# Graph attention's one-hot matrices, first half of a step: from one VectorE comparison to nine ScalarE activations

## The chip, the cores and the metric

One core of a Trainium2 chip runs one program. The metric is the device time of one execution in microseconds (us), start to end. Engines are named as in the profile: PE is TensorE's matmuls, PEld its weight loads, DVE is VectorE, ACT is ScalarE, POOL is GpSimd, SP is SyncE. Each engine works through its own instructions in order, and the engines wait for one another on semaphores.

## The reference, cut to what matters

The model works on 3125 nodes of 256 features and 50000 edges, which come sorted by destination. Four parts follow one another, each added to x: two graph convolutions, a mixture of experts, graph attention, and a routed feed-forward part. Only graph attention is touched:

```
q = (x @ Wq + bq).reshape(n, HEADS, D);  k, v likewise     # 8 heads of 32
logits  = einsum('ehd,ehd->eh', q[dst], k[src]) / sqrt(32)
seg_max = segment_max(logits, dst)
expv    = exp(logits - seg_max[dst])
denom   = segment_sum(expv, dst)
agg     = segment_sum(expv / denom[dst] * v[src], dst)
```

## The kernel before, in words

The edges are laid out in 416 slots of up to 128 edges each, so that all destinations of a slot lie in one block of 128 nodes. What a slot sends is called a message. Attention's loop takes U = 16 slots in a step, so there are STEPS = 26 steps. It is software-pipelined: in round i of 28 (`for i in range(STEPS + 2)`), the engines make the logits of step i, the running maxima, weights and first eight sums of step c = i - 1, and the last eight sums of step e = i - 2. The order on every engine is written out by hand.

- **POOL** (L1809) gathers the key and value rows of one slot with one indirect DMA each, into a ring of KV = 38 buffers in `early`, `late` and `X`. Before gather g it waits for the message that frees the buffer (`msg_set`).
- **PE, fetch(i, j)** (L1843) multiplies the turned one-hots `oht` of two slots with the three bf16 parts of Q, six matmuls into a bank of `pq`. It waits for `oht_set`, and reads two positions into registers behind that wait.
- **PE, sum_up(c, lo, hi)** is two lines per slot: L1864 blanks four columns of the running sum `pm`, and L1866 adds `oh[:, k, :]` times the slot's message. For slot s it waits for `corrected` (at k = 0), for `oh_ready` (the one-hots of its half), for `taken` at s - 1, and for the message. At k = 0 and k = 8 it first reads sixteen positions into registers.
- **ACT, take** (L1936) copies a running sum of 264 numbers out of `pm` into `total`, once per slot. Between its takes ACT has five kinds of small work per step: `ends` (L1949), `factor` (L1956, an Exp), `grow` (L1961), `wx` (L1967, an Exp) and `LT` (L1973).
- **DVE** (`step(i)`) has per step eight products `qk` (L1988) and their sums `L` (L1997), eight messages (L2025), the segmented scans over `MT` (L2039, L2045, L2086, L2093) with the crossing between slots (L2055 to L2083), `less` (L2101), the next `oht` (L2006), the correction of the running sum (L2111), and the one-hots `oh` (L2012).

`oh` is [128 edges, 16 slots, 128 destinations] in f32: 1.0 where the destination's number within its block, `dl`, equals the lane's number. `one_hots(c, half)` makes eight slots of it in one TENSOR_TENSOR with is_equal, and both of its inputs, `lane` and `dl`, lie in SBUF. Half 0 is called after `multiply(i, 4)`, half 1 at the end of the round. A half may be written when PE has summed the same half of the step before (`product`).

DVE's order around the first half, and what follows it up to the next round:

```
multiply(i, 4); one_hots(c, 0); scan L2093; reduce(i, 4); message(e, 14, 16)
multiply(i, 5); less L2101; reduce(i, 5); turned_one_hots(i + 1) L2006; correction L2111
message(c, 0, 2); multiply(i, 6); ... ; message(c, 6, 8); one_hots(c, 1)
next round: multiply(i + 1, 0); wait for lt_set; scan L2039
```

PE's order over the same stretch: p_grow (L1899, L1900), fetch(i, 6), sum_up(e, 13, 14), turn of MT (L1907, waits for that scan and for `grow`), fetch(i, 7), sum_up(e, 14, 16), fetch(i + 1, 0) (waits for L2006), sum_up(c, 0, 2), fetch(i + 1, 1), sum_up(c, 2, 5), turn of L (L1917), fetch(i + 1, 2), sum_up(c, 5, 8). ACT copies what L1917 made (L1973), and DVE's scan L2039 waits for that.

Of the kernel before, what the change touches and what calls it, by code (L numbers as in the profile page):

```python
# [6 lines left out]
P = 128  # L7
# [3 lines left out]
ALU = mybir.AluOpType  # L11
ACT = mybir.ActivationFunctionType
# [5 lines left out]
U = 16  # L18
# [19 lines left out]
def wait_count(eng, sem, value):  # L38

    if isinstance(value, int) and value <= 0:  # L40
        return
    eng.wait_ge(sem, value)


def gnn_program(nc, a, out):
# [17 lines left out]
    STEPS = SLOTS // U  # L63
# [23 lines left out]
    with ExitStack() as top:  # L87
# [7 lines left out]
        def sem(name):  # L95
            in_use.append(nc.alloc_semaphore(name=name))
            return in_use[-1]
# [8 lines left out]
        def keep(name, shape, dt=F32):  # L106
            return top.enter_context(nc.sbuf_tensor(name, shape, dt))
# [17 lines left out]
        ones = keep("ones", [P, P])  # L125
        lane = keep("lane", [P, P])
# [10 lines left out]
        scale = keep("scale", [P, BLOCKS])  # L137
# [204 lines left out]
        with ExitStack() as ph:  # L342
            def banks(flat):
# [43 lines left out]
            on = cut([TH, 2, CS], BF16)  # L387
# [16 lines left out]
            dl = cut([P, SLOTS])  # L404
# [45 lines left out]
            staged, z_turned, zt_set, product, taken = (  # L450
                sem("h1_staged"), sem("h1_turned"), sem("h1_zt"), sem("h1_product"), sem("h1_taken"))
# [690 lines left out]
        with ExitStack() as ph:  # L1142
# [9 lines left out]
            bias = sb("m_bias", [P, EXP])  # L1152
# [23 lines left out]
            if True:  # L1176
# [90 lines left out]
                with ExitStack() as ph2:  # L1267
                    po = [ph2.enter_context(nc.psum_tensor(f"h2_po{k}", [P, 512], F32)) for k in range(4)]
                    product, taken = sem("h2_product"), sem("h2_taken")
# [403 lines left out]
        with ExitStack() as sum_ph:  # L1673
# [7 lines left out]
            dl = qsb("dl", [P, SLOTS])  # L1681
# [59 lines left out]
            with ExitStack() as ph:  # L1741
# [8 lines left out]
                for room, size in zip(carves, (EARLY, LATE, BLOCKS * D)):  # L1750
# [4 lines left out]
                oh = sb("a_oh", [P, U, P])  # L1755
# [32 lines left out]
                brk_in = [sem(f"a_brk_in{half}") for half in range(2)]  # L1788
                (row_in, oht_set, q_set, multiplied, reduced, lt_turned, lt_set, scanned, spread, ends_set, ends_in,
                 cross_chain, cross_set, starts_in, start_chain, mt_set, mt_turned, grown_set, factor_set, at_first_set,  # L1790
                 factors, grow_set, corrected, less_set, weight_set, oh_ready, msg_set, product, taken,
                 cleared, blank_set) = (sem(f"a_{n}") for n in (
                     "row_in", "oht_set", "q_set", "multiplied", "reduced", "lt_turned", "lt_set", "scanned", "spread",
                     "ends_set", "ends_in", "cross_chain", "cross_set", "starts_in", "start_chain", "mt_set", "mt_turned",
                     "grown_set", "factor_set", "at_first_set", "factors", "grow_set", "corrected", "less_set",
                     "weight_set", "oh_ready", "msg_set", "product", "taken", "cleared", "blank_set"))
                block = ph.enter_context(nc.Block())
                reason = "a slot's block is below BLOCKS"

# [31 lines left out]
                def _(pe):  # L1831
# [19 lines left out]
                    def sum_up(c, lo, hi):  # L1851
                        if not 0 <= c < STEPS:
                            return
                        for k in range(lo, hi):
                            s = U * c + k
                            if k % 8 == 0:
                                banks["at"] = load_at(1, s, 8, PE_ONLY, 3 * BANK)
                                banks["ahead"] = load_at(2, s, 8, PE_ONLY, 3 * BANK)
                            if k == 0:
                                pe.wait_ge(corrected, c + 1)  # L1860
                            pe.wait_ge(oh_ready, 2 * c + 1 + k // (U // 2))
                            wait_count(pe, taken, s - 1)
                            pe.wait_ge(msg_set, s // 2 + 1)
                            nc.tensor.matmul(pm[:, VW:][:, bass.ds(banks["ahead"][k % 8], 4)], identb[:, :], none[:, 0:4], start=True,  # L1864
                                             stop=False, skip_group_check=True)
                            nc.tensor.matmul(pm[:, bass.ds(banks["at"][k % 8], VW)], oh[:, k, :], msg[:, s % MSGS, :], start=False,  # L1866
                                             stop=False, skip_group_check=True).then_inc(product, 1)
# [8 lines left out]
                    for i in range(STEPS + 2):  # L1876
                        c, e = i - 1, i - 2
                        on = 0 <= c < STEPS
# [43 lines left out]
                @block.scalar  # L1922
                def _(act):
                    banks = {}

                    def take(c, lo, hi):
                        if not 0 <= c < STEPS:
                            return
                        for k in range(lo, hi):
                            s = U * c + k  # L1930
                            if k % 8 == 0:
                                banks["of"] = load_at(3, s, 8, ACT_ONLY, 3 * BANK)
                                banks["to"] = load_at(4, s, 8, ACT_ONLY, (BLOCKS - 1) * VW)
                            wait_count(act, product, s)
                            wait_count(act, taken, s)
                            nc.scalar.activation(total[:, bass.ds(banks["to"][k % 8], VW)],  # L1936
                                                 pm[:, bass.ds(banks["of"][k % 8], VW)], ACT.Copy).then_inc(taken, 1)

                    act.wait_ge(blank_set, 1)
                    act.wait_ge(cleared, 9)  # L1940
                    for i in range(STEPS + 2):
                        c, e = i - 1, i - 2
                        on = 0 <= c < STEPS
                        take(e, 8, 9)
                        if on:
                            act.wait_ge(spread, c + 1)
                            wait_count(act, ends_in, c)
                            for n, at in enumerate((0, P - 1)):
                                nc.scalar.activation(ends[:, n, :], of_slot[:, :], ACT.Copy, scale=MT[:, at:at + 1])\  # L1949
                                    .then_inc(ends_set, 1)  # L1950
                        take(e, 9, 11)
                        take(e, 11, 12)
                        if on:
                            act.wait_ge(grown_set, c + 1)
                            wait_count(act, at_first_set, c)
                            nc.scalar.activation(factor[:, :], grown[:, :], ACT.Exp, scale=SCALE).then_inc(factor_set, 1)  # L1956
                        take(e, 12, 13)
                        if on:
                            act.wait_ge(factors, c + 1)
                            wait_count(act, corrected, c)  # L1960
                            nc.scalar.activation(grow[:, :], p_grow, ACT.Copy).then_inc(grow_set, 1)  # L1961
                        take(e, 13, 14)
                        take(e, 14, 16)
                        if on:
                            act.wait_ge(less_set, c + 1)
                            wait_count(act, msg_set, PR * c)
                            nc.scalar.activation(wx[:, :, :], less[:, :, :], ACT.Exp, scale=SCALE).then_inc(weight_set, 1)  # L1967
                            take(c, 0, 2)
                            take(c, 2, 4)
                        if i < STEPS:  # L1970
                            act.wait_ge(lt_turned, i + 1)
                            wait_count(act, scanned, i)
                            nc.scalar.activation(LT[:, :], pl, ACT.Copy).then_inc(lt_set, 1)  # L1973
                        if on:
                            take(c, 4, 6)
                            take(c, 6, 8)

                @block.vector
                def _(dve):
# [26 lines left out]
                        nc.vector.tensor_scalar(oht[:, i % 2, :, :], dlrow[:, :, :], number[:, 0:1], None, ALU.is_equal)\  # L2006
                            .then_inc(oht_set, 1)

                    def one_hots(c, half):
                        wait_count(dve, product, U * (c - 1) + U // 2 * (half + 1))  # L2010
                        at = slice(U // 2 * half, U // 2 * (half + 1))
                        nc.vector.tensor_tensor(oh[:, at, :], lane[:, :].unsqueeze(1).broadcast_to([P, U // 2, P]),  # L2012
                                                dl[:, U * c + U // 2 * half:U * c + U // 2 * (half + 1)].unsqueeze(2)
                                                .broadcast_to([P, U // 2, P]), ALU.is_equal).then_inc(oh_ready, 1)

                    def message(c, lo, hi):
                        if not 0 <= c < STEPS:
# [12 lines left out]
                    def step(i):  # L2030
                        c, e = i - 1, i - 2
                        on = 0 <= c < STEPS
                        half = c % 2
# [53 lines left out]
                                .then_inc(start_chain, 1)  # L2087
                        multiply(i, 4)
                        if on:
                            one_hots(c, 0)  # L2090
                        if on:
                            dve.wait_ge(start_chain, 3 * c + 3)
                            nc.vector.tensor_tensor_scan(MT[:, ::-1], brk[:, half, P:0:-1], MT[:, ::-1], starts[:, 1:2], ALU.add,  # L2093
                                                         ALU.max).then_inc(mt_set, 1)
# [11 lines left out]
                        if on:  # L2106
                            at = load_at(1, U * c, 1, DVE_ONLY, 3 * BANK)[0]
# [11 lines left out]
                        reduce(i, 7)  # L2119
                        message(c, 6, 8)  # L2120
                        if on:
                            one_hots(c, 1)

                    nc.vector.memset(none[:, :], 0.0).then_inc(cleared, 1)
                    nc.vector.memset(share8[:, :], 1.0 / HEADS).then_inc(cleared, 1)
# [364 lines left out]
```

## Time and profile before

| what | value |
| --- | --- |
| median of 3 runs | 2105.16 us (2103.08 to 2109.51) |
| the profiled execution, its own time | 2104.1 us |
| its span | 2102.5 us |
| attention's loop | from 1138.1 us (first gather) to 1761.7 us (last take) |
| busy over the span | PE 76%, DVE 63%, POOL 36%, ACT 31% |

A row of a timeline begins with start and duration in us, then engine, line and operation; brackets give how long the engine had been idle before it and what ended that. Rows of groups give busy time and mean, then idle time and its releasers. "issue" is a wait for nothing that the profile shows. Starts count more than ends, since the records of neighbouring instructions on an engine overlap a little.

### The profile page before, as it was taken

The numbers are of one execution on the slowest core, as the hardware profiler recorded it, in microseconds if no ns is written. First come the engines' busy times: TensorE is split into PE (matmuls) and PEld (weight loads), VectorE is DVE, ScalarE is ACT, GpSimd is POOL, SyncE is SP. The second block draws the span as 40 slices with busy tenths as digits, with TensorE's granted clock in tenths as the row PEclk, the third lists the DMA queues.
The fourth block names the chain that finished last, engine by engine and source line by source line (L and its number), as shares of the span: only waits on it lengthen the run. The fifth ranks groups of instructions, "written<-read, shape, count | busy, mean of one in ns | idle before, by whom it ended". The sixth has DMA issues, their size and how long they took to land. (4 is left out here: it accounts for less than half of the span.)

```text
span 2102.5 us, 37018 instructions
## 1 busy us (share of the span) xinstructions
PE 1602.6 (76%) x9101; PEld 1165.2 (55%) x9102; DVE 1318.9 (63%) x2759; ACT 659.0 (31%) x1613; POOL 746.7 (36%) x786
## 2 busy tenths in 40 slices
PE   4499999699880299991096788888888886309998
PEld 3366777466570166661085455555555554309887
DVE  8797666322262022224476888999899994885943
ACT  4555555400041122220021232333223333446332
POOL 7200000030005411115402777777777770573000
PEclk9699999899865599996598799999999998756999
DMA  5345321165711211212424777777777763000001
GB/s 150 37 157 193 125 112 69 47 233 189 269 60 61 80 65 62 65 62 70 139 76 143 224 221 208 210 219 210 205 211 217 212 191 113 0 1 33 0 0 61
DMA packets 117345, 262.89 MB, mean 125 GB/s; under 512 B 23998, under 2 KB 67251, under 8 KB 116795
## 3 DMA queue, kind: packets, MB, share of 16 engines
q0 software_dynamic: 41856, 133.37, 22.1%
q1 hardware_dynamic: 66703, 119.38, 16.9%
q10 hardware_dynamic: 8652, 8.43, 1.3%
q8 instruction: 75, 1.23, 0.2%
q14 instruction: 59, 0.48, 0.1%
HBM read 198.02 MB, written 63.49 MB: 124 GB/s over the span
## 5 line engine op out<-in xcount | busy, mean ns | idle before, releaser
L1866 PE MATMUL a_pm<-a_msg,a_oh 128*128 128x264 f32 x832 | 282.9, 454 | 0.1
L1809 POOL DMA_INDIRECT early<-kv_d,src_i x198 | 222.3, 1123 | 167.9 <-POOLq L1733 107.8
L1936 ACT ACTIVATE a_total<-a_pm x416 | 162.4, 390 | 358.7 <-PE a_pm L1866 318.8
L1843 PE MATMUL a_pq<-a_Q,a_oht 128*128 x1248 | 202.3, 296 | 43.6 <-DVE a_oht L2006 23.7
L1843 PEld LDWEIGHTS a_pq<-a_Q,a_oht 128*128 128x128 bf16 x1248 | 124.3, 101 | 132.9 <-issue 100.8
L311 PE MATMUL b_pc<-G,X 128*128 128x384 bf16 x925 | 196.4, 326 | 0.0
L582 ACT ACTIVATE X<-b_pb 128x400 bf16<-128x400 f32 x296 | 148.6, 504 | 116.0 <-PE b_pb L922 115.6
L754 DVE TENSOR_TENSOR early<-iota_k,slot_key 128x1600 bf16<-128x1600 bf16 x148 | 146.6, 990 | 54.7 <-PE b_pb L922 54.5
L922 PE MATMUL b_pb<-early,oh_b 128*128 128x200 bf16 x1184 | 155.8, 253 | 16.3 <-DVE early L754 11.2
L1809 POOL DMA_INDIRECT X<-kv_d,src_i x130 | 145.2, 1117 | 39.6 <-issue 39.0
L1866 PEld LDWEIGHTS a_pm<-a_msg,a_oh 128*128 128x128 f32 x832 | 133.4, 202 | 31.2 <-issue 5.8
L1585 DVE TENSOR_TENSOR m_hid<-m_ph,m_b 128x512 f32<-128x512 f32 x56 | 38.7, 692 | 171.9 <-PE m_ph L1514 171.9
L922 PEld LDWEIGHTS b_pb<-early,oh_b 128*128 x1184 | 110.0, 98 | 60.0 <-issue 25.7
L1997 DVE TENSOR_REDUCE a_L<-a_qk 128x16 f32<-128x512 f32 x208 | 139.7, 672 | 2.0
L311 PE MATMUL e_pc<-G3b,c_ring 128*128 128x384 bf16 x825 | 139.5, 326 | 0.0
L1203 POOL MEMSET X<- 128x512 f32 x1 | 0.5, 525 | 353.5 <-PE e_pc L311 353.5
L1864 PE MATMUL a_pm<-a_none,identb 128*128 128x4 bf16 x416 | 72.4, 174 | 54.4 <-issue 28.0
L311 PEld LDWEIGHTS e_pc<-G3b,c_ring 128*128 128x128 bf16 x825 | 80.8, 98 | 49.5
L1809 POOL DMA_INDIRECT late<-kv_d,src_i x88 | 97.5, 1107 | 26.8 <-issue 26.5
L1514 PE MATMUL m_ph<-m_w,m_zt 128*128 x224 | 106.7, 599 | 0.1
L1529 PE MATMUL m_py<-m_w,m_ht 128*128 x448 | 106.0, 380 | 0.8 <-ACT m_ht L1566 0.8
L1497 POOL DMA_DIRECT2D y_d<-m_y x56 | 30.3, 541 | 214.1 <-DVE m_y L1591 194.4
(402 smaller groups left out, 3147.3 us busy)
## 6 DMA issues: line engine op xcount, KB each, us to landing
cg_d<-X SPq DMA_DIRECT2D x33, 800.0 KB, 3.3
c_ring<-cg_d SPq DMA_DIRECT2D x33, 800.0 KB, 4.4
a_dlrow<-dlr_d SPq DMA_DIRECT2D x26, 512.0 KB
m_w<-in_L_ffn_W SPq DMA_DIRECT2D x16, 512.0 KB, 9.8
zs_d<-zero SPq DMA_DIRECT2D x7, 1024.0 KB, 6.4
m_zin<-zs_d SPq DMA_DIRECT2D x56, 128.0 KB, 2.1
y_d<-m_y POOLq DMA_DIRECT2D x56, 128.0 KB, 2.0
kv_d<-a_kv SPq DMA_DIRECT2D x26, 260.0 KB, 2.0
```

The lines of the kernel that those rows point to most:

```text
L311: last = nc.tensor.matmul(pc[n % 2][:, 0:PARTS * HID], counts[:, a_, :], G3[:, a_, :], start=(a_ == 0), stop=(a_ == SB - 1))
L582: nc.scalar.activation(c_held[:, j % HELD, :, lo:lo + NPB * W].rearrange("p a (s w) -> p s a w", w=W), pb[n % 4][:, 0:NPB * KEYS].rearrang ...
L754: nc.vector.tensor_tensor(key_ring[:, u % 4, :, :].rearrange("p n (c d) -> p n c d", d=2), iota_k[:, :].rearrange("p (c d) -> p c d", d=2) ...
L922: last = nc.tensor.matmul(pb[n % 4][:, s * KEYS:(s + 1) * KEYS], oh_b[:, h * P:][:, bass.ds(at[k], P)], key_ring[:, u % 4, 2 * k + h, :], ...
L1514: last = nc.tensor.matmul(phid[k][:, :], zt[:, k, c, :], w1[:, bass.ds(at + c * EH, EH)], start=(c == 0), stop=(c == KC - 1))
L1529: last = nc.tensor.matmul(py[k][:, 0:D], ht[:, k, c, :], w2[:, bass.ds(at + c * D, D)], start=(c == 0), stop=(c == HC - 1))
L1809: pool.indirect_dma_start(kvr[g % KV // 2][:, g % 2, :], None, kv_d[:, :], bass.IndirectOffsetOnAxis(ap=src_i[:, g:g + 1], axis=0))\
L1843: done = nc.tensor.matmul(pq[p % PQ][:, k, :], oht[:, i % 2, 2 * j + k, :], q_rows[:, m * D:][:, bass.ds(where[k], D)], start=(k == 0 and ...
L1864: nc.tensor.matmul(pm[:, VW:][:, bass.ds(banks["ahead"][k % 8], 4)], identb[:, :], none[:, 0:4], start=True, stop=False, skip_group_check= ...
L1866: nc.tensor.matmul(pm[:, bass.ds(banks["at"][k % 8], VW)], oh[:, k, :], msg[:, s % MSGS, :], start=False, stop=False, skip_group_check=Tru ...
L1936: nc.scalar.activation(total[:, bass.ds(banks["to"][k % 8], VW)], pm[:, bass.ds(banks["of"][k % 8], VW)], ACT.Copy).then_inc(taken, 1)
L1997: nc.vector.tensor_reduce(L[:, i % 2, 2 * j:2 * j + 2, :], qk[:, p % 2, :, :].rearrange("p k (n d) -> p k n d", d=HD), AX.X, ALU.add)\
```

## The change

ScalarE makes the one-hots of the first eight slots of a step, in two parts. For each slot `apart` computes |dl - lane| over 128 x 128 numbers, with `dl` as a bias per partition: eight activations, in pairs behind the takes of slots 9, 10, 12 and 13 of step e. Then one activation over 128 x 1024, `Relu(1 - x)` in place, makes them 1 or 0; it stands behind the take of slot 14. VectorE keeps the comparison of the last eight slots. A semaphore `apart_set` orders ScalarE's two parts, and `oh_ready` is split in two (`oh_ready` for the first half, `oh_rear` for the second).

```diff
 # PE, sum_up
-pe.wait_ge(oh_ready, 2 * c + 1 + k // (U // 2))
+pe.wait_ge(oh_ready if k < U // 2 else oh_rear, c + 1)
 # ACT
+def apart(c, lo, hi):
+    if not 0 <= c < STEPS:
+        return
+    wait_count(act, product, U * (c - 1) + U // 2)
+    for k in range(lo, hi):
+        nc.scalar.activation(oh[:, k, :], lane[:, :], ACT.Abs, scale=-1.0,
+                             bias=dl[:, U * c + k:U * c + k + 1]).then_inc(apart_set, 1)
+def one_hots(c):
+    if not 0 <= c < STEPS:
+        return
+    act.wait_ge(apart_set, U // 2 * (c + 1))
+    part = oh[:, 0:U // 2, :]
+    nc.scalar.activation(part, part, ACT.Relu, scale=-1.0, bias=ones[:, 0:1]).then_inc(oh_ready, 1)
...
-take(e, 9, 11)
+take(e, 9, 10)
+apart(c, 0, 2)
+take(e, 10, 11)
+apart(c, 2, 4)
 take(e, 11, 12)
...
 take(e, 12, 13)
+apart(c, 4, 6)
...
 take(e, 13, 14)
-take(e, 14, 16)
+apart(c, 6, 8)
+take(e, 14, 15)
+one_hots(c)
+take(e, 15, 16)
 # DVE
-def one_hots(c, half):
-    wait_count(dve, product, U * (c - 1) + U // 2 * (half + 1))
-    at = slice(U // 2 * half, U // 2 * (half + 1))
+def one_hots(c):
+    wait_count(dve, product, U * c)
+    at = slice(U // 2, U)
...
 multiply(i, 4)
-if on:
-    one_hots(c, 0)
...
 message(c, 6, 8)
 if on:
-    one_hots(c, 1)
+    one_hots(c)
```

## Rows read from the trace of the kernel before

**Rows 1.** Busy us by stretch: length, then PE, PEld, DVE, ACT, POOL; PEclk, DMA, GB/s.
```profile
1337.06:1359.34 22.28, 18.95 (x110) 12.40 (x110) 20.96 (x44) 7.15 (x22) 17.41 (x17) 1.00 0.77 215
1359.34:1382.93 23.59, 20.02 (x108) 13.06 (x108) 20.96 (x43) 7.09 (x22) 18.71 (x17) 0.93 0.74 209
1220.34:1727.43 507.09, 430.19 (x2377) 283.65 (x2376) 462.17 (x925) 158.05 (x485) 399.20 (x355) 0.96 0.75 212
```

**Rows 2.** Waits from 1200 to 1740 us: waiter, releaser, total us, times, longest.
```profile
DVE a_MT L2039 <- ACT a_LT L1973: 26.9, 23, 3.0
PE a_pq L1843 <- DVE a_oht L2006: 19.1, 23, 0.9
```

**Rows 3.** Timeline of one round, DVE, PE and ACT, from 1405 to 1424 us.
```profile
1405.12 1.20 DVE L2012 TENSOR_TENSOR a_oh<-lane,dl 128x1024 f32<-128x1024 f32 x1
...
1406.79 0.46 PE L1907 MATMUL a_pb<-ident,a_MT 128*128 128x128 f32 x2
...
1409.14 0.69 PE L1866 MATMUL a_pm<-a_msg,a_oh 128*128 128x264 f32 x2
1409.22 0.73 DVE L2006 TENSOR_SCALAR a_oht<-a_dlrow,number 128x2048 bf16<-128x2048 bf16 x1
1409.41 0.39 ACT L1936 ACTIVATE a_total<-a_pm  x1 [1.93 <-PE a_pm L1866]
...
1410.04 0.44 DVE L2111 TENSOR_TENSOR a_pm<-a_pm,a_grow 128x264 f32 x1
...
1410.68 1.06 PE L1843 MATMUL a_pq<-a_Q,a_oht 128*128 x6 [0.85 <-DVE a_oht L2006]
...
1413.10 0.18 PE L1864 MATMUL a_pm<-a_none,identb 128*128 128x4 bf16 x1 [1.36 <-DVE a_msg L2025]
...
1417.17 0.38 PE L1917 MATMUL a_pb<-ident,a_L 128*128 128x128 f32 x2
...
1417.90 0.42 DVE L2039 TENSOR_TENSOR_SCAN a_MT<-a_brk,a_LT 128x128 f32<-128x128 f32 x1 [0.67 <-ACT a_LT L1973]
...
1423.39 0.39 ACT L1936 ACTIVATE a_total<-a_pm  x1 [1.37 <-PE a_pm L1866]
```

**Rows 4.** Timeline of PE and DVE around a drop of the granted clock.
```profile
1364.91 0.91 PE L1843 MATMUL a_pq<-a_Q,a_oht 128*128 x6 [0.81 <-DVE a_oht L2006]
1367.22 0.17 PE L1864 MATMUL a_pm<-a_none,identb 128*128 128x4 bf16 x1 [1.41 <-issue]
...
1370.24 1.23 PE L1866 MATMUL a_pm<-a_msg,a_oh 128*128 128x264 f32 x2
...
1373.17 0.42 DVE L2039 TENSOR_TENSOR_SCAN a_MT<-a_brk,a_LT 128x128 f32<-128x128 f32 x1 [1.72 <-ACT a_LT L1973]
```

**Rows 5.** ScalarE's groups over the run that are nearest to the new activations.
```profile
L1094 ACT ACTIVATE qkv_stage<-X,shift,scale 128x256 f32 (+1 forms) x26 | 15.3, 591 | 13.5 <-PEq L1692 13.5
L1213 ACT ACTIVATE early<-early,dinv 128x128 f32<-128x128 f32 x25 | 7.8, 386 | 14.1 <-DVE early L1249 14.1
L1566 ACT ACTIVATE m_ht<-m_pht 128x512 f32<-128x512 f32 x56 | 33.4, 597 | 106.1 <-PE m_pht L1522 106.1
L1561 ACT ACTIVATE m_zt<-m_pz 128x256 f32<-128x256 f32 x56 | 21.5, 384 | 89.9 <-PE m_pz L1507 89.9
```

**Rows 6.** What POOL's idle time ahead of its gathers ended with: total us, times.
```profile
  issue: 125.0, 410
...
  DVE a_msg L2025: 1.5, 5
```

**Rows 7.** Timeline: two gathers behind one another, and the comparison that meets the second.
```profile
1414.18 0.95 POOL L1809 DMA_INDIRECT early<-kv_d,src_i  x1 [0.30 <-issue]
1415.40 1.22 DVE L2012 TENSOR_TENSOR a_oh<-lane,dl 128x1024 f32<-128x1024 f32 x1
1415.43 2.01 POOL L1809 DMA_INDIRECT early<-kv_d,src_i  x1 [0.30 <-issue]
```

**Rows 8.** ScalarE's table load ahead of an Exp, from the groups by line.
```profile
L1418 ACT ACT_TABLE_LOAD x1 | 1.3, 1283 | 1.8 <-PEq L1012 1.8
```

More of the change, by code:

```diff
@@ L1790, in gnn_program @@
                  cross_chain, cross_set, starts_in, start_chain, mt_set, mt_turned, grown_set, factor_set, at_first_set,
-                 factors, grow_set, corrected, less_set, weight_set, oh_ready, msg_set, product, taken,
+                 factors, grow_set, corrected, less_set, weight_set, apart_set, oh_ready, oh_rear, msg_set, product, taken,
                  cleared, blank_set) = (sem(f"a_{n}") for n in (
@@ L1795, in gnn_program @@
                      "grown_set", "factor_set", "at_first_set", "factors", "grow_set", "corrected", "less_set",
-                     "weight_set", "oh_ready", "msg_set", "product", "taken", "cleared", "blank_set"))
+                     "weight_set", "apart_set", "oh_ready", "oh_rear", "msg_set", "product", "taken", "cleared", "blank_set"))
                 block = ph.enter_context(nc.Block())
@@ L2007, in turned_one_hots @@
                             .then_inc(oht_set, 1)
-                    def one_hots(c, half):
-                        wait_count(dve, product, U * (c - 1) + U // 2 * (half + 1))
-                        at = slice(U // 2 * half, U // 2 * (half + 1))
+                    def one_hots(c):
+                        wait_count(dve, product, U * c)
+                        at = slice(U // 2, U)
                         nc.vector.tensor_tensor(oh[:, at, :], lane[:, :].unsqueeze(1).broadcast_to([P, U // 2, P]),
-                                                dl[:, U * c + U // 2 * half:U * c + U // 2 * (half + 1)].unsqueeze(2)
-                                                .broadcast_to([P, U // 2, P]), ALU.is_equal).then_inc(oh_ready, 1)
+                                                dl[:, U * c + U // 2:U * c + U].unsqueeze(2).broadcast_to([P, U // 2, P]),
+                                                ALU.is_equal).then_inc(oh_rear, 1)
                     def message(c, lo, hi):
```

## The prediction, made before the changed kernel ran

> **What bounds the kernel now.** I first read busy time by stretch [rows 1]. Over 22 rounds of attention's loop DVE is busy 462.17 of 507.09 us (91%), PE 85%, POOL 79%, ACT 31%. A round lasts 507.09/22 = 23.05 us, and is one of two kinds: 22.3 us with the granted clock at 1.00, or 23.6 us at 0.93. DVE's work is the same in both (20.96), so DVE's share alone does not set the pace.
>
> Second, the waits [rows 2]. Two of them form a loop. DVE's scan L2039 waits for ACT's copy of what PE turned in L1917 (26.9 us in 23 rounds). And PE's first fetch for the next round waits for DVE's L2006 (19.1 us in 23 rounds, 0.83 each). PE's idle 1.41 of "issue" at L1864 [rows 4] stands where sixteen positions are read into registers.
>
> Third, one round [rows 3]. PE ends the products of step e with the pair that starts at 1409.14 and lasts 0.69, so at 1409.83. It idles 0.85, fetches at 1410.68, reads registers, and starts step c's sums at 1413.10. From there it runs nearly without a wait to L1917 at 1417.17, and DVE starts L2039 at 1417.90 after an idle 0.67. So a round is set by DVE from L2039 to L2006, then by PE from the fetch to L1917. A slow round confirms it [rows 4]: a pair of L1866 takes 1.23 instead of 0.69, DVE's wait at L2039 grows to 1.72, and the round is that much longer. Delay on PE is passed on whole.
>
> **What the change takes away.** 26 DVE comparisons of 1.20 us. From L2012's start at 1405.12 the next DVE instruction comes 1.13 us later in the trace of that round, so DVE's stretch from L2039 to L2006 loses 1.13. If DVE were alone this would be 26 x 1.13 = 29 us. It is not alone. L2006 would start at 1408.09 and end at 1408.82. PE is then still summing up to 1409.83: that part waits for L1907 (1406.79), which follows PE's own sum 13 and cannot start sooner. So PE can fetch at about 1409.9 (as elsewhere in the round, some 0.1 behind the last sum), not 1410.68: 0.75 us saved, the 0.83 of [rows 2] less 0.1. The remaining 0.38 of DVE's 1.13 turn into a wait. The next late thing is the correction L2111: it needs the product that ends at 1409.83, so it stays near 1410.0 [rows 3], and DVE idles about 1 us in front of it where it idled nearly nothing. The messages behind it stay where they are; the first is done before PE needs it at 1412.35. L1917 comes 0.75 earlier, and DVE's wait of 0.67 at L2039 goes. After that PE has its own round of 22.3 - 0.75 = 21.6 us with hardly a wait on anybody, and DVE has 20.96 - 1.2 = 19.8 busy. **Term 1:** 23 rounds show the wait, 23 x 0.75 = 17 us.
>
> **The clock.** Of the 22 rounds 12 are long ones. 22 x 22.3 = 491 of 507 us leave 16 us for drops of the granted clock from 1.00 (2.4 GHz) to 0.5 (1.2 GHz), one with two in it: 13 drops of 1.25 us. The one I followed comes right behind PE's quietest stretch, in which it idled 0.81, fetched for 0.91 and idled 1.41 [rows 4]. The change removes the 0.81 and leaves the 1.41, so the stretch is less quiet. I can bound the effect only: no drop goes (0), or all go (16 us). Since one of the two idle pieces goes, I take about half. **Term 2:** 8 us, between 0 and 16.
>
> **What it adds.** Eight Abs of 128x128 with a bias per partition, and a Relu of 128x1024, per step. For an Abs the rows give 386 ns (L1213, 128x128 with one operand per partition, a Relu), 384 (L1561, 256 numbers with none) and, as the upper end, 591 (L1094, 256 numbers with two) [rows 5]. L1213 is nearest, and I take it: a pair is 0.77. From 256 to 512 numbers an activation grows from 384 to 597 [rows 5], 0.83 ns a number, so 1024 numbers cost 386 + 896 x 0.83 = 1130 ns. ACT gets 8 x 0.386 + 1.13 = 4.2 us per round on top of 7.15 of 22.28 [rows 1]: 52% of 21.6. What hides it are the gaps in which it waits for PE: 1.37 before the take of slot 10, where the first pair stands, and 1.93 before that of slot 15, where the Relu stands [rows 3]. Behind the new work are queued, in this order, takes, `factor`, `grow` and `wx`; PE's product s waits for the take two slots back, PE's L1907 for `grow`, DVE's first message for `wx`. The new wait on `product` asks for less than the take before it already did, and the one on `apart_set` for ACT's own pairs, the last of them a take earlier. At 591 a pair is 1.18 and still fits 1.37. I enter 0. The pair I am least sure of stands ahead of `grow`; with its cover gone it costs 0.77 a round, 23 x 0.77 = 18 us, the upper bound, and cancels term 1. SP and POOL issue the same transfers, and no step is moved past their queues.
>
> A rule of the Trainium skill speaks against the move. The trace: DVE does these 1024 numbers in 1.2 us, ACT by the sum above in 4.2. "ScalarE: Activation LUTs", section "Rules for kernel authors", says that relu, max, min and add belong on VectorE. By that rule the work is simply 3.5 times dearer; it would matter if ACT were near its limit, which its 31% do not show.
>
> **Sum.** Against the profiled execution's own 2104.1 us: -17 - 8 = 2079. The median of the runs is 1 us higher, so 2080.
>
> **Rivals.** *POOL is the real pace (no change).* POOL's 416 gathers stand 0.30 apart ("issue", 125.0 us in 410 places) and it waits only 1.5 us for messages [rows 6]: it is never held, which is how a bound engine looks. If so, only what slows gathers counts, and if the comparison does not, nothing changes: 2104. For: that idle row. Against: at 0.95 + 0.30 us a gather, 16 take 20.0 us [rows 7], less than PE's 21.6; and a gather that starts under L2012 took 2.01 instead of 0.95 [rows 7], which is what the change removes once a step. If POOL was the pace and this is the cause, 1.06 per step goes, 23 x 1.06 = 24 us: the same time as my forecast by another way.
>
> The Trainium skill, "SBUF — State Buffer", section "Who interferes with whom", says a DVE instruction with two SBUF inputs contends with GpSimd's SBUF reads, but infers that writing DMA descriptors is not held up by it. By the first part POOL gains; by the inference the rival's 2104 would stand. The 2.01 speaks for the first.
>
> *All the drops go, 17 + 16.* 2104 - 33 = 2071. For: every quiet stretch loses a third of its idle time. Against: 1.41 us of idle stays in it.
>
> *Slower: Abs is not in the table that Exp uses.* Then each step changes tables at four places: Exp (L1956), Abs, Exp (L1967), Abs, each 1.283 [rows 8]. The two ahead of an Exp are in the loop, since DVE waits for `factor` and for `wx`. That is 2 x 1.283 - 0.75 = 1.8 us a round, 23 rounds: +42, so 2146 at most. It decides as soon as one reload per Exp appears. Against: Copy and Relu (L1561, L1566) ran on the table loaded for Exp at L1418 with no load of their own [rows 5, 8], and Relu is half of the new work; only Abs is unseen. The skill's "ScalarE: Activation LUTs", section "Table sets: the hidden batching unit", lists relu and abs in every set; no row here shows Abs.
>
> **How the numbers follow.** About 0.3% (6 us) is what a measurement tells from no change. Forecast case, between 2072 and 2097 (PE bound, some drops left, or POOL's 24 us): 0.55. All drops gone and a little more, 2062 to 2072: 0.18. POOL holds or other waits eat the gain, 2098 to 2111: 0.16. Slower: 0.11, of it 0.06 for tables. Faster 0.73, same 0.16, slower 0.11. The range leaves out the slower cases and the outer part of no change below: 2066 (term 2 in full, 2071, and 5 for waits of PE that go with it) to 2103 (ACT's upper bound, with hardly a drop gone).
>
> **What would show it.** Right: L2006 no longer releases PE's L1843; DVE's wait at L2039 falls below 0.3 and one of about 1 us appears before L2111, released by PE's L1866; clean rounds last 21.6 us; the 23.6 kind is rarer; Abs rows read about 0.39 and the Relu 1.13, with PE not waiting longer for takes. Wrong: rounds still at 22.3; waits of DVE at L1988 for gathers (POOL as the pace); more than one table load in the loop; PE's L1864 waiting for ACT's takes.

## The result and the profile after

The changed kernel takes 2070.17 us, median of four runs (2067.14 to 2074.79), against 2106.65 us before (2103.08 to 2109.51, also four): a ratio of 0.983, 95% interval 0.9805 to 0.9855, or 36 us less. The execution that was profiled took 2074.79, the slowest of the four, against 2104.1 before, so the profiles show 29 of the 36 us. The span fell by 29.4 us, and attention's loop (its last take ends at 1732.1 instead of 1761.7 us) accounts for all of that.

Busy time by stretch, changed kernel; the columns are those of [rows 1]. The first stretch is 22 rounds, the second a short round, the third a long one.

```profile
1230.49:1704.67 474.18, 420.63 (x2371) 278.59 (x2370) 434.98 (x902) 231.84 (x683) 354.35 (x347) 0.98 0.77 223
1380.23:1401.30 21.07, 18.74 (x108) 12.14 (x108) 19.78 (x42) 10.50 (x31) 16.20 (x17) 1.00 0.78 232
1357.80:1380.23 22.43, 19.94 (x112) 13.21 (x112) 19.83 (x43) 10.65 (x32) 17.25 (x18) 0.97 0.80 231
```

22 rounds take 474.18 us instead of 507.09 [rows 1], 32.9 less. A short round takes about 21.2 us instead of 22.3, which makes 22 x 1.1 = 24.2 us. The rest, 8.7 us, is slow clock: 474.2 - 22 x 21.2 = 7.8 us in long rounds, or six drops of 1.25 to 1.3 us, where there were 13. DVE's work is 19.8 us a round (20.96 before), ACT's 10.5 (7.2 before). The windows here start at the comparison of the second half, the only one that is left; counted from that one, the 22 rounds before are 1230.65 to 1737.72, the same 507 us. Behind them the changed kernel lost 3.5 us again, on the way to the last take, first the kernel before, then the changed one (the clock is the last figure but two):

```profile
1737.72:1761.66 23.94, 20.06 (x93) 12.71 (x91) 14.54 (x31) 11.89 (x34) 0.00 (x0) 0.93 0.00 1
```
```profile
1704.67:1732.11 27.44, 23.82 (x93) 15.13 (x90) 13.68 (x30) 15.32 (x43) 0.00 (x0) 0.75 0.00 1
```

The granted clock was 0.75 there instead of 0.93, and 32.9 - 3.5 = 29.4 us of the span remain. In a second profile of the changed kernel (run 10) the same stretch took 24.2 us at 0.93, so this loss comes and goes between executions of the same kernel.

What the engines wait for, changed kernel, from 1200 to 1740 us; the columns are those of [rows 2].

```profile
DVE a_pm L2131 <- PE a_pm L1866: 23.7, 25, 2.1
DVE a_MT L2061 <- ACT a_LT L1995: 6.2, 6, 1.3
POOL early L1809 <- DVE a_msg L2047: 5.8, 16, 1.2
```

Both waits of [rows 2] are gone or nearly so: no row is left in which PE's fetch waits for the turned one-hots, and the scan's wait for LT fell from 26.9 to 6.2 us. In their place DVE waits 0.95 us a round in front of the correction (L2131; L2111 in the kernel before), for PE. And POOL's gathers now sometimes wait for a buffer, up to 1.2 us, which they hardly did before (1.5 us in 5 places over the whole loop [rows 6]).

One wait that the prediction names as a sign of being wrong seems to appear: PE's L1864 waits more for ACT's takes. First the kernel before, then the changed one:

```profile
PE a_pm L1864 <- issue: 28.0, 21, 1.5
...
PE a_pm L1864 <- ACT a_total L1936: 16.9, 25, 1.5
```
```profile
PE a_pm L1864 <- ACT a_total L1936: 36.9, 40, 1.5
...
PE a_pm L1864 <- issue: 9.8, 8, 1.4
```

It is the same idle time under another name. PE idles about 1.37 us at the first sum of a step in both kernels, where it reads sixteen positions. In most rounds a take now ends last in that time, and the profile puts the wait down to it. In run 3, where ScalarE has none of the new work, the same two rows read 33.6 and 14.0 us.

One round of the changed kernel, PE, DVE and ACT, to be read against [rows 3]:

```profile
1391.41 0.38 PE L1899 MATMUL a_pb<-ident,a_at_first 8*128 8x8 f32 x2
1391.51 0.46 DVE L2113 TENSOR_TENSOR_SCAN a_MT<-a_brk,a_starts,a_MT 128x128 f32<-128x128 f32 x1
...
1393.17 0.38 PE L1907 MATMUL a_pb<-ident,a_MT 128*128 128x128 f32 x2
...
1393.49 0.91 PE L1843 MATMUL a_pq<-a_Q,a_oht 128*128 x6
1393.76 1.14 ACT L1952 ACTIVATE a_oh<-a_oh,ones 128x1024 f32<-128x1024 f32 x1
...
1394.48 0.73 DVE L2028 TENSOR_SCALAR a_oht<-a_dlrow,number 128x2048 bf16<-128x2048 bf16 x1
...
1395.05 0.69 PE L1866 MATMUL a_pm<-a_msg,a_oh 128*128 128x264 f32 x2
...
1395.94 1.04 PE L1843 MATMUL a_pq<-a_Q,a_oht 128*128 x6 [0.20 <-issue]
1395.95 0.44 DVE L2131 TENSOR_TENSOR a_pm<-a_pm,a_grow 128x264 f32 x1 [0.74 <-PE a_pm L1866]
...
1398.34 0.18 PE L1864 MATMUL a_pm<-a_none,identb 128*128 128x4 bf16 x1 [1.36 <-issue]
```

And two more rows of the kernel before, PE's timeline of the round in [rows 3]:

```profile
1405.03 0.38 PE L1899 MATMUL a_pb<-ident,a_at_first 8*128 8x8 f32 x2
...
1407.56 0.91 PE L1843 MATMUL a_pq<-a_Q,a_oht 128*128 x6 [0.31 <-issue]
```

Count from L1899. The turn of MT (L1907) comes 1.76 us later in both kernels. The fetch behind it (L1843, fetch(i, 7)) comes 2.53 us later before and 2.08 after: 0.45 saved, 0.31 of it the idle called "issue". The fetch for the next round comes 5.65 later before and 4.53 after. So PE saves 1.12 us a round, 0.45 up to fetch 7 and 0.67 more up to the next round's first fetch. From there to the first sum (L1864) it is 2.4 in both.

The new work on ScalarE, from the groups by line of the changed kernel:

```profile
L1944 ACT ACTIVATE a_oh<-lane,dl 128x128 f32<-128x128 f32 x208 | 70.8, 391 | 0.0
L1952 ACT ACTIVATE a_oh<-a_oh,ones 128x1024 f32<-128x1024 f32 x26 | 29.7, 1141 | 0.0
L1974 ACT ACT_TABLE_LOAD x1 | 1.3, 1283 | 0.0
```

### The profile page after: what moved, and what is told of

The parts are those of the page before. It is cut to its first block and busy times, and to the rows that moved or that the text cites. A ratio compares the mean times of both kernels' runs of the same rounds, so it can differ in the third digit from the quotient of the medians.

```text
span 2073.1 us, 37226 instructions
## 1 busy us (share of the span) xinstructions
PE 1597.6 (77%) x9101; PEld 1163.4 (56%) x9102; DVE 1288.0 (62%) x2733; ACT 745.5 (36%) x1847; POOL 707.0 (34%) x786
## 3 DMA queue, kind: packets, MB, share of 16 engines
q0 software_dynamic: 41856, 133.37, 22.2%
## 5 line engine op out<-in xcount | busy, mean ns | idle before, releaser
L1866 PE MATMUL a_pm<-a_msg,a_oh 128*128 128x264 f32 x832 | 278.6, 448 | 0.4
L1809 POOL DMA_INDIRECT early<-kv_d,src_i x198 | 202.0, 1020 | 168.8 <-POOLq L1733 107.8
L1843 PE MATMUL a_pq<-a_Q,a_oht 128*128 x1248 | 199.9, 292 | 24.1 <-DVE a_qk L2010 9.7
L1843 PEld LDWEIGHTS a_pq<-a_Q,a_oht 128*128 128x128 bf16 x1248 | 122.4, 100 | 111.9 <-issue 79.0
L1809 POOL DMA_INDIRECT X<-kv_d,src_i x130 | 132.8, 1022 | 40.2 <-issue 35.4
L1864 PE MATMUL a_pm<-a_none,identb 128*128 128x4 bf16 x416 | 72.2, 174 | 52.8 <-ACT a_total L1936 37.6
L311 PEld LDWEIGHTS b_pc<-G,X 128*128 128x128 bf16 x925 | 87.2, 98 | 23.3
```

The source lines that it names most:

```text
L311: last = nc.tensor.matmul(pc[n % 2][:, 0:PARTS * HID], counts[:, a_, :], G3[:, a_, :], start=(a_ == 0), stop=(a_ == SB - 1))
L1809: pool.indirect_dma_start(kvr[g % KV // 2][:, g % 2, :], None, kv_d[:, :], bass.IndirectOffsetOnAxis(ap=src_i[:, g:g + 1], axis=0))\
L1843: done = nc.tensor.matmul(pq[p % PQ][:, k, :], oht[:, i % 2, 2 * j + k, :], q_rows[:, m * D:][:, bass.ds(where[k], D)], start=(k == 0 and ...
```

## The experiments

Eleven runs followed, in three groups. Each was compared with the kernel before on its own chip, whose median was 2109.12 us for runs 1 to 4, 2110.14 for 5 to 8 and 2110.19 for 9 to 11. The diffs are shortened. Short rounds, below, are rounds between two starts of the turned one-hots (L2006, or its line in that kernel) without a slow stretch.

**1. The comparison behind the scan** (kernel before).

```diff
-multiply(i, 4); one_hots(c, 0); scan L2093
+multiply(i, 4); scan L2093; one_hots(c, 0)
```

> The kernel before, with the first half's comparison moved on VectorE from in front of the fourth scan (L2093) to right behind it. Loop theory (the pace is the chain from VectorE's L2039 to L2006, then PE from its first fetch to L1917): MT is ready 1.13 us earlier but L2006 is not, PE still waits for L2006 and what it saves at its turn of MT becomes more of that wait: 2100 to 2108 us. Port theory (the gain comes from GpSimd's gathers, which VectorE's comparison holds up): the comparison is still there, 2105. A time under 2090 would say that MT alone was the late thing.

Measured: 2113.22 us, ratio 1.0025 (1.0012 to 1.0039), a little slower than the loop theory's range. PE's waits at its fetches, 1200 to 1700 us; first the kernel before, then this one:

```profile
PE a_pq L1843 <- DVE a_oht L2006: 18.2, 22, 0.9
PE a_pq L1843 <- issue: 9.3, 36, 0.3
```
```profile
PE a_pq L1843 <- DVE a_oht L2006: 24.7, 22, 1.2
PE a_pq L1843 <- issue: 1.5, 8, 0.2
```

With MT earlier, the 0.31 of "issue" at fetch 7 is gone (7.8 us less in all), and PE's wait for L2006 grows by nearly as much, from 0.83 to 1.12 a round. That is PE's full slack to VectorE, and it is the 1.1 us that the change won. Short rounds still last 22.3 us. The "issue" idle was a wait for VectorE in disguise: PE's instruction stream stood at the wait for MT and could not read fetch 7's positions ahead. (That order is in the code; the trace shows the idle time and when it goes.)

**2. The comparison behind the turned one-hots** (kernel before).

```diff
-multiply(i, 4); one_hots(c, 0); scan L2093
+multiply(i, 4); scan L2093
 ...
 turned_one_hots(i + 1)
+one_hots(c, 0)
 correction L2111
```

> The kernel before, with the first half's comparison moved on VectorE behind L2006 and ahead of the correction of the running sum. Nothing goes to ScalarE and VectorE has the same work. Loop theory: L2006 comes 1.13 us earlier as in the changed kernel, and the comparison fills the idle time that the changed kernel has before the correction: 20 to 33 us faster, 2073 to 2086. Port theory, and the theory that VectorE's total work (91% busy) is what counts: two comparisons per round as before, 2100 to 2108.

Measured: 2099.28 us, ratio 0.9959 (0.9943 to 0.9974): faster, but by 9 or 10 us instead of 20 to 33. A few rounds lasted 21.2, the mean was 22.9. DVE's waits for gathers, 1222 to 1680 us:

```profile
DVE a_qk L1988 <- DMA early<-kv_d,src_i: 10.9, 15, 1.7
...
DVE a_qk L1988 <- DMA X<-kv_d,src_i: 9.4, 15, 1.4
...
DVE a_qk L1988 <- DMA late<-kv_d,src_i: 2.4, 6, 1.1
```

In the kernel before there is 0.7 us of this in the same stretch. The loop through L2006 was opened as expected, and POOL became the pace: it ends a pair's gathers 2.5 us before DVE uses them at the least and 3.9 in the middle (4.1 and 7.2 in the changed kernel). How near this bound is, the mean of a gather over the loop shows (the last figure before the second bar, in ns); here the largest group of gathers, first in the kernel before, then in the changed one:

```profile
L1809 POOL DMA_INDIRECT early<-kv_d,src_i x198 | 222.3, 1123 | 167.9 <-POOLq L1733 107.8
```
```profile
L1809 POOL DMA_INDIRECT early<-kv_d,src_i x198 | 202.0, 1020 | 168.8 <-POOLq L1733 107.8
```

With 0.30 between two gathers, sixteen take 22.8 and 21.1 us, and in this run 16 x (1.13 + 0.30) = 22.9. Both theories of the gain hold half of the truth here.

**3. ScalarE's part left out** (changed kernel). The one-hots of the first step are used throughout.

```diff
-for k in range(lo, hi):
-    activation(oh[:, k, :], ..., ACT.Abs, ...)
+    # the same at c == 0 only
-part = oh[:, 0:U // 2, :]
+part = oh[:, 0:U // 2, :] if c == 0 else oh[:, 0, 0:4]
```

> The changed kernel with ScalarE's work on the one-hots left out from the second step on (one activation of four numbers stays as the signal), so the one-hots of the first step are used throughout. If ScalarE's 4.2 us per round are wholly hidden: 2070, within 5 us of the changed kernel. If takes come late by them: 2050 to 2064.

Measured: 2073.03 us, ratio 0.9838 (0.9812 to 0.9864), short rounds 21.2. ScalarE's work costs nothing that can be measured.

**4. A reduction in the comparison's old place** (changed kernel). It sums `lane` seven times over, 896 numbers, into seven that nobody reads; it lasts 1.07 us.

```diff
 multiply(i, 4)
+tensor_reduce(spare[:, :], lane broadcast to [P, 7, P], AX.X, ALU.add)
 scan (fourth)
```

> The changed kernel with a VectorE reduction of about 1.1 us, which reads one SBUF operand and writes seven numbers, where the comparison used to stand. Loop theory: VectorE's time in that place is all that counted, so the whole gain goes, 2098 to 2110. Port theory: the reduction does not hold up GpSimd's gathers as the comparison of two SBUF operands did, so most of the gain stays, 2070 to 2085.

Measured: 2107.85 us, ratio 0.9999 (0.9984 to 1.0014). The whole gain is gone, though GpSimd is not the pace. From its waits, 1222 to 1680 us (lines are two further down here):

```profile
DVE a_MT L2063 <- ACT a_LT L1997: 27.5, 20, 3.3
...
PE a_pq L1845 <- DVE a_oht L2030: 16.4, 20, 0.9
POOL early L1811 <- DVE a_msg L2049: 8.2, 11, 1.4
```

Both waits of the loop are back, PE's for the turned one-hots with 0.82 a round as before the change, and POOL runs ahead until it is stopped by full buffers. Its gathers take 1.09 us on average here, against 1.13 before and 1.02 in the changed kernel, so GpSimd was freed in part only; but since it waits, still faster gathers would not help. The time on VectorE in that place has to go.

**5. The same reduction behind the turned one-hots** (changed kernel).

```diff
 turned_one_hots(i + 1)
+tensor_reduce(spare[:, :], lane broadcast to [P, 7, P], AX.X, ALU.add)
 correction
```

> The changed kernel with the same VectorE reduction of about 1.1 us as in the run with the reduction in place, now behind L2028 (the turned one-hots) and ahead of the correction: the place that the comparison had in the run that moved it there, but with one SBUF operand. If two things set the pace, the loop through L2028 and GpSimd's gathers, and only the second comparison of two SBUF operands held the gathers to 22.8 us a round: 2066 to 2080. If that run missed because VectorE's work does not fit in that place: 2092 to 2102, as there.

Measured: 2070.52 us, ratio 0.9817 (0.98 to 0.9833), short rounds 21.2. VectorE has as much to do in that place as in run 2, less 0.1 us, and here it costs nothing. What differs is the kind of instruction. One round of it:

```profile
1394.80 1.07 DVE L2129 TENSOR_REDUCE a_spare<-lane 128x7 f32<-128x896 f32 x1
1395.30 0.95 POOL L1811 DMA_INDIRECT early<-kv_d,src_i  x1 [0.30 <-issue]
```

Of the 44 gathers that begin while the reduction runs, in this run and run 4, 40 took 0.94 to 0.96 us; the other four, 1.18 to 1.28, are all in run 4 and began in the reduction's last 0.13 us, with a scan of two SBUF tensors behind it (others that began there kept 0.95). Of the 37 that begin while a comparison runs, in the kernel before, 35 took 1.40 to 2.32 us ([rows 7] has one). A comparison of two SBUF tensors lengthens the gathers and a reduction of one does not.

**6. VectorE's other comparison left out as well** (changed kernel).

```diff
+if c:
+    tensor_copy(oh[:, U // 2, 0:4], oh[:, U // 2, 4:8]).then_inc(oh_rear, 1)
+    return
 tensor_tensor(oh[:, at, :], ..., ALU.is_equal).then_inc(oh_rear, 1)
```

> The changed kernel with the second half's comparison left out from the second step on (a copy of four numbers stays as the signal). If PE sets its own pace now, at 21.2 us a round: within 8 us of the changed kernel, 2062 to 2072. If VectorE still sets it: another 1.1 us a round, 2040 to 2050.

Measured: 2071.18 us, ratio 0.982 (0.9802 to 0.9839), short rounds 21.2. VectorE's waits, 1200 to 1700 us:

```profile
DVE a_MT L2064 <- ACT a_LT L1995: 27.0, 23, 2.3
DVE a_pm L2134 <- PE a_pm L1866: 21.8, 24, 1.6
```

The 1.0 us a round saved on VectorE turns almost wholly into its wait for LT, which is 27.0 us here and 6.2 in the changed kernel; the wait in front of the correction stays. So VectorE has room in the changed kernel. It has no wait for gathers in either, which leaves PE's own stream as the pace. The gathers' mean stays at 1.02 us too: removing this comparison as well did not shorten them.

**7. Matmuls of zeros in PE's idle stretch** (changed kernel), where it reads sixteen positions.

```diff
 # fetch(i, j), behind the six matmuls
+if j == 0 and i > 1:
+    for _ in range(5):
+        done = matmul(pq[p % PQ][:, :, :], identb, none broadcast to [P, 2, D],
+                      start=False, stop=False, skip_group_check=True)
 done.then_inc(q_set, 1)
```

> The changed kernel with five matmuls of zeros over 512 columns added behind the first fetch of a round, into the bank of that fetch and ahead of its signal, where PE otherwise idles 1.4 us while it reads registers; the sum is unchanged. If the drops of PE's granted clock follow that idle stretch: no drop is left in the 22 rounds (5 before), 2060 to 2068. If PE is held by its own instructions there: rounds longer by what the five cost, 2075 to 2095.

Measured: 2070.61 us, ratio 0.9812 (0.9787 to 0.9838), so no gain. But the granted clock did what was expected. Busy time from 1222 to 1680 us, first the changed kernel, then this one (the clock is the last figure but two), and this one's waits for gathers:

```profile
1222.00:1680.00 458.00, 406.08 (x2295) 268.67 (x2295) 421.06 (x872) 223.60 (x657) 351.93 (x344) 0.98 0.79 228
```
```profile
1222.00:1680.00 458.00, 423.11 (x2377) 269.65 (x2375) 418.10 (x862) 221.34 (x653) 355.01 (x339) 1.00 0.78 225
```
```profile
DVE a_qk L2015 <- DMA early<-kv_d,src_i: 7.4, 10, 2.4
...
DVE a_qk L2015 <- DMA X<-kv_d,src_i: 4.2, 6, 1.5
DVE a_qk L2015 <- DMA late<-kv_d,src_i: 4.0, 6, 1.3
```

No drop is left in this stretch, so the idle stretch is what they followed. What that gave went to waits for gathers: rounds are 21.2 to 22.6, 21.8 on average. The changed kernel has no such row. Its gathers end 4 us and more before use, a lead that it wins in a slow round at the start (23.2 us there, 22.2 here). In this run the smallest lead of a step is 2.5 to 3.7 us in steps 3 to 20, counted from 0, and the gathers of these steps take 1.06 us on average instead of 1.02: 16 x 0.04 = 0.6 us a round. In the last four steps the lead is 4 us or more, the gathers take 1.02, and the last three rounds 21.2 us each.

**8. Positions read four at a time** (changed kernel).

```diff
-if k % 8 == 0:
-    banks["at"] = load_at(1, s, 8, ...); banks["ahead"] = load_at(2, s, 8, ...)
+if k % 4 == 0:
+    banks["at"] = load_at(1, s, 4, ...); banks["ahead"] = load_at(2, s, 4, ...)
```

> The changed kernel with PE's positions for the running sums read four slots at a time instead of eight, so the read ahead of a step's first sum is half as long. If PE sets the pace and these reads are its longest idle: 0.3 to 0.7 us a round less, 2050 to 2063. If the reads cost the same wherever they stand, or GpSimd's gathers are next at about 21 us: 2066 to 2072.

Measured: 2077.81 us, ratio 0.985 (0.9834 to 0.9867), slower than either expectation. Rounds last 21.5 to 22.1 us, one 22.8, with no drop of the clock before 1700 us. As in run 7 the gathers come late: they take 1.05 us on average, POOL never waits more than 0.3 us between two, and DVE waits for them:

```profile
DVE a_qk L2010 <- DMA early<-kv_d,src_i: 3.8, 7, 0.8
...
DVE a_qk L2010 <- DMA X<-kv_d,src_i: 2.6, 5, 1.5
```

At 1.05 + 0.30 us, 16 gathers take 21.6 us, close to these rounds' 21.8. What the split reads cost or save on PE itself can't be told behind that.

**9. The zeros from the fetch of step 5 on** (changed kernel, `i > 4` in the diff of run 7).

> The changed kernel with the same five matmuls of zeros per round, but only from the fetch of step 5 on. With them in every round the drops were gone, yet rounds lasted 21.7 us on average, because GpSimd's gathers never got ahead: they ended 2.5 to 3 us before use, against 4 us and more in the changed kernel, which wins that lead in the slow rounds of the start. If the lead is what was missing: rounds of 21.2 us without exception, 2062 to 2068. If the matmuls themselves lengthen rounds: 21.6 or more on average as before, 2070 to 2078.

Measured: 2067.1 us, ratio 0.9794 (0.9769 to 0.9818). In the profiled execution the clock stayed at 1.00 and 17 rounds in a row lasted 21.1 to 21.4 us; near the end gathers came late again and two rounds took 21.8 and 22.7:

```profile
1222.00:1680.00 458.00, 427.87 (x2422) 275.12 (x2420) 425.38 (x877) 224.45 (x661) 353.81 (x343) 1.00 0.79 228
```

So the matmuls don't lengthen a round. The lead is 4.0 to 4.9 us here from step 2 to step 19, and 2.9 at step 20, where the late rounds begin.

**10. The changed kernel again.**

> The changed kernel as it is, on the same chip and in the same rounds as its variants: 2070, ratio 0.982 to 0.984, rounds of 21.2 us with about five longer ones. Nothing tells theories apart here but how steady that is.

Measured: 2069.04 us, ratio 0.9809 (0.9785 to 0.9833), short rounds 21.2 and five long ones among the 21 from the fifth turned one-hots on, as in the first profile. Run 9 is 2 us below it with intervals that overlap: the version with zeros may be the fastest, which these runs don't establish.

**11. The second comparison in eight pieces** (changed kernel).

```diff
-tensor_tensor(oh[:, at, :], lane..., dl..., ALU.is_equal)
+for k in range(U // 2, U):
+    tensor_scalar(oh[:, k, :], lane[:, :], dl[:, U * c + k:U * c + k + 1], None, ALU.is_equal)
```

> The changed kernel with the second half's comparison made by eight VectorE instructions of 128x128, each with one SBUF tensor and a scalar per partition. PE sets the pace and VectorE has some 0.7 us to spare per round: if eight take up to 1.8 us instead of 1.2, still 2068 to 2074. If gathers are held up by any comparison, nothing changes for them; if only two SBUF tensors hold them, the gathers' mean falls under 1.02 us.

Measured: 2071.5 us, ratio 0.9811 (0.9787 to 0.9835). The pieces take 36.6 us in 22 steps, 1.7 a step instead of 1.2, and cost nothing. The gathers' mean is 1.02 us, as in the changed kernel. The expectation took that for a test of whether pieces hold gathers up, but run 6 has the same mean with that comparison left out, so it is none. The single gathers decide it: 31 begin while a piece runs, and they took 0.94 to 1.03 us. One of them:

```profile
1401.90 1.65 DVE L2035 TENSOR_SCALAR a_oh<-lane,dl 128x128 f32<-128x128 f32 x8
1402.48 0.95 POOL L1809 DMA_INDIRECT early<-kv_d,src_i  x1 [0.30 <-issue]
```

## Why the prediction was right, and where its sizes were off

The direction and the range (2066 to 2103) held; the forecast of 25 us less fell short of 36, or of 29 between the two profiled executions. The measured 2070 lies where the prediction put all the drops gone (2062 to 2072, chance 0.18). Six drops stayed, so that case did not come true: the time was reached by a larger term 1.

- **The loop** was right. PE no longer waits for the turned one-hots, DVE's wait for LT fell to 0.27 us a round, and the wait of about 1 us before the correction appeared. Run 4 puts the time back on VectorE in the old place and loses everything.
- **Term 1 was mis-sized**: 0.75 us a round expected, 1.1 measured, so 24 us instead of 17, and short rounds of 21.2 instead of 21.6. The step that failed is "PE is then still summing up to 1409.83", taken as fixed because L1907 "cannot start sooner". L1907 indeed did not; what comes behind it did, by 0.45. I had read the idle 0.31 in front of fetch 7 as PE's own. Run 1 shows that it was the wait for MT passed on. The 0.67 at the next fetch was close to the 0.75.
- **Term 2**, 8 us of clock within bounds of 0 and 16, came out at 8.7: 13 drops became six. That the number is so near owes something to luck, since half of the bounds was a guess and the other runs with the same idle stretch (3, 5, 6, 10 and 11) have five to eight. That the idle stretch brings the drops on was read from one place; runs 7 and 9, in which zeros fill it, and run 8, in which it is split, have none in these rounds.
- **ACT's cost of nothing** was right: Abs 391 ns (386 expected), Relu 1141 (1130), one table load, and run 3 without them is no faster. The Trainium skill, "ScalarE: Activation LUTs", section "Rules for kernel authors", puts such work on VectorE, and the trace agrees about the price (four pairs of 0.68 and 1.14 us, 3.9, in place of 1.2); the slack decided. Its section "Table sets: the hidden batching unit" lists abs in every set, and the one load in the loop agrees.
- **POOL as the pace** was rejected too easily. I set 20.0 us for 16 gathers, from the 0.95 us of one that nothing meets, against PE's 21.6. The mean is what counts: 1.12 us before and 1.02 after. With 0.30 between two, 16 gathers take 22.8 us before and 21.1 after, about a round in either kernel. Run 2 shows that with two comparisons a round POOL cannot follow at 21.2; its rounds were 22.9. So the change took away two bounds at once: VectorE's time in the loop, and one of the two comparisons that lengthen gathers. Messages, which also read two SBUF tensors, still do so: in the kernel before, 67 of the 167 gathers that begin under one took over 1.1 us. Moving the comparison alone gives 9 or 10 us, taking it off VectorE with equal time left in its place (run 4) gives none, and equal time in the place of run 2, but of the kind that leaves gathers alone (run 5), costs nothing.
- **What lengthens gathers**: the inference of the Trainium skill, "SBUF — State Buffer", section "Who interferes with whom", that a tensor_tensor does not hold up descriptor writing, does not fit these gathers: 35 of 37 were lengthened. Its rule that a DVE instruction with two SBUF inputs contends with GpSimd's SBUF reads fits them.
- The slower rival, a change of tables, did not occur.

What stays open: why gathers take 1.06 us in run 7 when their lead is about 3 us, and 1.02 when it is 4 us or more, with the same instructions on POOL and on VectorE. It may be how they fall against VectorE's comparison and messages, which no run controlled. Run 9 starts with the lead and is steady for 17 rounds, which fits.

## What to carry to other kernels

When one instruction leaves a busy engine, look for everything it held: who waits for what stands behind it, what the waiting engine could have read ahead, and which other engine's instructions last longer under it. Idle time called "issue" right behind a wait may be that wait. If a move gains less than the loop promises, look for a second engine of nearly the same pace, and test each with a stand-in of equal length but another kind.

## What the runs showed of the hardware that was not expected

- An indirect gather on GpSimd that begins under a comparison of two f32 SBUF tensors ends 0.8 us after the comparison does, or 1.15 if it began in the comparison's last quarter (2.01 us instead of 0.95 when it starts 0.03 behind the comparison's start [rows 7], 1.44 when it starts 0.59 behind). Under a reduction, or a comparison with one SBUF tensor and a scalar per partition, it mostly keeps its 0.95 (runs 4, 5 and 11).
- The drops of TensorE's granted clock from 1.00 to 0.5 followed the idle time in one stretch of the round, from fetch 7 to the first sum. In 22 rounds there were seventeen with 2.5 us of idle there (run 1), thirteen and sixteen with 2.2 us (the kernel before, run 4), twelve with 1.1 to 2.6 us (run 2), five to eight with 1.4 to 1.6 us (the changed kernel, runs 3, 5, 6, 10 and 11), and none before 1700 us with about 0.9 us (run 8) or 0.3 to 1.2 us (runs 7 and 9). Yet run 9 saved 2 us at most, within the noise, and in run 7 waits for gathers took the place of the drops.
